# Attention scores from two fp32r parts in the two halves of the TensorE array

## The diff under test

Queries and keys are split into two fp32r parts, high and low, and three products (high-high, low-high, high-low) are stacked in 48 rows, in place of six in 96. ScalarE writes the high part and VectorE subtracts it from the source, straight into the low part; GpSimd has no part in the split. The query parts have one buffer, where they had two. Key heads 0 to 3 stand in rows 0 to 47 of the array's inputs, key heads 4 to 7 in rows 64 to 111, each with its two rows for the maximum behind them. A step now takes two query heads of a key head in the one half and two of another in the other. Each stack is read by two DMAs for each half of the heads, and the maxima are sent by two.

```diff
--- before
+++ after
@@ -51,15 +51,21 @@
-Q_PART = (0, 1, 2, 0, 1, 0)
-K_PART = (0, 0, 0, 1, 1, 2)
+
+Q_PART = (0, 1, 0)
+K_PART = (0, 0, 1)
 TERMS = len(Q_PART)
-Q_RUNS = ((0, 3, 0, 1), (0, 2, 3, 1), (0, 1, 5, 1))
-K_RUNS = ((0, 1, 0, 3), (1, 1, 3, 2), (2, 1, 5, 1))
+Q_RUNS = ((0, 2, 0), (0, 1, 2))
+K_RUNS = ((0, 0, 2), (1, 2, 1))
+WRITTEN = 16 * (len(Q_RUNS) + len(K_RUNS))
 ROWS = TERMS * D
 ROWS_MAX = ROWS + 2
+
+SIDES = 2
+SIDE = P // SIDES
+PAIRS = KV // SIDES
 RSQRT_STEPS = 3 + 3 * NEWTON
...
@@ -163,20 +169,18 @@
         newton = sb("newton", [P, NT])
         xn = sb("xn", [P, ST, E])
-        q_part = sb("q_part", [P, 2, EC, 3, S], BF16)
-        q_rest = sb("q_rest", [P, EC, P])
-        k_part = sb("k_part", [P, 3, S], BF16)
-        k_rest = sb("k_rest", [P, S])
+        q_part = sb("q_part", [P, EC, 2, S], F32R)
+        k_part = sb("k_part", [P, 2, S], F32R)
         ctx_cur = sb("ctx_cur", [P, 2, ST, KV * D])
-        q_stack = sb("q_stack", [ROWS_MAX, 2, H, S], BF16)
-        k_stack = sb("k_stack", [ROWS_MAX, 2, KV, S], BF16)
+        q_stack = sb("q_stack", [P, 2, PAIRS * G, S], F32R)
+        k_stack = sb("k_stack", [P, 2, PAIRS, S], F32R)
         v_aug = sb("v_aug", [P, 2, ST, KV, 32])
-        maxes = sb("maxes", [P, 2, ST, HALF * G])
-        max_part = sb("max_part", [P, ST, 2, HALF * G], BF16)
-        max_rows = sb("max_rows", [2 * HALF * G, S], BF16)
-        probs = sb("probs", [P, 2, ST, G, S])
+        maxes = sb("maxes", [P, 2, ST, SIDES, HALF * 2])
+        max_part = sb("max_part", [P, ST, SIDES, 2, HALF * 2], BF16)
+        max_rows = sb("max_rows", [2 * HALF * G, S], F32R)
+        probs = sb("probs", [P, 2, ST, SIDES, 2, S])
         out_t = sb("out_t", [P, 2, HALF, S])
         rden = sb("rden", [P, HALF * G])
         out_norm = sb("out_norm", [P, 2, HALF * G * D])
...
@@ -274,18 +275,19 @@
                 if n >= 1:
                     write_queries(b, n)
-                sp.wait_ge(k_split, b + 1)
-                for part, _, term, times in K_RUNS:
+                sp.wait_ge(job_read["key"], b + 1)
+                for part, term, times in K_RUNS:
                     sp.dma_start(k_scr[bass.ds(b, 1)].rearrange("o p t s -> p (o t) s")[:, term:term + times],
-                                 k_part[:, part:part + 1].to_broadcast([P, times, S])).then_inc(parts_written, 16)
+                                 k_part[:, part:part + 1].bitcast(F32).to_broadcast([P, times, S])).then_inc(parts_written, 16)
                 if n == 0:
                     write_queries(b, n)
             def write_queries(b, n):
-                sp.wait_ge(q_split, 2 * b + 2)
-                for part, n_parts, term, _ in Q_RUNS:
+                for st in range(ST):
+                    sp.wait_ge(job_read[f"query_{st}"], b + 1)
+                for part, n_parts, term in Q_RUNS:
                     sp.dma_start(q_scr[bass.ds(b, 1)].rearrange("o (c p) t s -> p (o c) t s", p=P)[:, :, term:term + n_parts],
-                                 q_part[:, n % 2, :, part:part + n_parts]).then_inc(parts_written, 16)
+                                 q_part[:, :, part:part + n_parts].bitcast(F32)).then_inc(parts_written, 16)
             def read_stack(b, n, half):
...
@@ -293,24 +295,29 @@
                 if n >= 2 and not isinstance(b, int):
                     free = sp.snap(free)
                 if half == 0:
-                    sp.wait_ge(parts_written, 96 * b + 96)
+                    sp.wait_ge(parts_written, WRITTEN * b + WRITTEN)
                 if n >= 2:
                     sp.wait_ge(scored, free)
-                heads = slice(half * HALF * G, (half + 1) * HALF * G)
-                kvs = slice(half * HALF, (half + 1) * HALF)
-                sp.dma_start(q_stack[0:ROWS, n % 2, heads, :],
-                             q_scr[bass.ds(b, 1)].rearrange("o (h d) t s -> (d t) (o h) s", d=D)[:, heads]).then_inc(stack_ready[half], 16)
-                sp.dma_start(k_stack[0:ROWS, n % 2, kvs, :],
-                             k_scr[bass.ds(b, 1)].rearrange("o (h d) t s -> (d t) (o h) s", d=D)[:, kvs]).then_inc(stack_ready[half], 16)
+                for side in range(SIDES):
+                    rows = slice(SIDE * side, SIDE * side + ROWS)
+                    pairs = slice(half * PAIRS // 2, (half + 1) * PAIRS // 2)
+                    heads = slice(half * PAIRS // 2 * G, (half + 1) * PAIRS // 2 * G)
+                    sp.dma_start(q_stack[rows, n % 2, heads, :].bitcast(F32),
+                                 q_scr[bass.ds(b, 1)].rearrange("o (r h d) t s -> r (d t) (o h) s", r=SIDES, d=D)[side][:, heads]).then_inc(stack_ready[half], 16)
+                    sp.dma_start(k_stack[rows, n % 2, pairs, :].bitcast(F32),
+                                 k_scr[bass.ds(b, 1)].rearrange("o (r h d) t s -> r (d t) (o h) s", r=SIDES, d=D)[side][:, pairs]).then_inc(stack_ready[half], 16)
             def send_max(b, n, half):
                 sp.wait_ge(job_read["max_a" if half == 0 else "max_b"], b + 1)
-                sp.dma_start(q_stack[ROWS:ROWS_MAX, n % 2, half * HALF * G:(half + 1) * HALF * G, :],
-                             max_rows[:]).then_inc(max_sent[half], 16)
+                for side in range(SIDES):
+                    sp.dma_start(q_stack[SIDE * side + ROWS:SIDE * side + ROWS_MAX, n % 2, half * HALF * 2:(half + 1) * HALF * 2, :].bitcast(F32),
+                                 max_rows[side * 2 * HALF * 2:(side + 1) * 2 * HALF * 2].bitcast(F32)).then_inc(max_sent[half], 16)
             for b in range(2):
+                if b == 0:
+                    sp.wait_ge(ones_set, 4)
                 write_parts(b, b)
                 if b == 1:
                     send_max(0, 0, 0)
...
@@ -398,11 +388,13 @@
                 k = 2 * half + st
                 pool.wait_ge(normed, 4 * b + k + 1)
-                cols = slice(half * HALF * G * D, (half + 1) * HALF * G * D)
-                row = x_res[:, bass.ds(ST * b + st, 1), cols].rearrange("p o c -> p (o c)")
-                nc.gpsimd.tensor_tensor(row, row, out_norm[:, st], ALU.add).then_inc(added, 1)
-
-            pool.wait_ge(ones_set, 3)
+                width = PAIRS // 2 * G * D
+                row = x_res[:, bass.ds(ST * b + st, 1), :].rearrange("p o (r c) -> p (o r) c", r=SIDES)
+                row = row[:, :, half * width:(half + 1) * width].rearrange("p r (k e) -> p r k e", e=2 * D)
+                new = out_norm[:, st].rearrange("p (k r e) -> p r k e", r=SIDES, e=2 * D)
+                nc.gpsimd.tensor_tensor(row, row, new, ALU.add).then_inc(added, 1)
+
+            pool.wait_ge(ones_set, 4)
             splitter = Splitter(nc, pool, stage, high_loaded, stage_loaded, weights_split)
             g, u, d = shared_src
             pieces = []
...
@@ -460,15 +444,15 @@
         def _(act):
             def query_high(b, n, st):
                 act.wait_ge(job_done[f"query_{st}"], b + 1)
-                if n >= 2:
-
-                    act.wait_ge(parts_written, 96 * b - 96)
-                nc.scalar.activation(q_part[:, n % 2, :, 0, st * P:(st + 1) * P], job_bank(f"query_{st}", n).rearrange("p (c s) -> p c s", s=P), ACT.Copy).then_inc(q_high[st], 1)
+                if n >= 1:
+
+                    act.wait_ge(parts_written, WRITTEN * b)
+                nc.scalar.activation(q_part[:, :, 0, st * P:(st + 1) * P], job_bank(f"query_{st}", n).rearrange("p (c s) -> p c s", s=P), ACT.Copy).then_inc(q_high[st], 1)
             def key_high(b, n):
                 act.wait_ge(job_done["key"], b + 1)
                 if n >= 1:
-                    act.wait_ge(parts_written, 96 * b)
+                    act.wait_ge(parts_written, WRITTEN * b)
                 nc.scalar.activation(k_part[:, 0], job_bank("key", n)[:, 0:S], ACT.Copy).then_inc(k_high, 1)
             def job(slot, b, n):
...
@@ -558,29 +542,25 @@
             def query_rest(b, n, st):
                 dve.wait_ge(q_high[st], b + 1)
-                if n >= 1 or st == 1:
-
-                    dve.wait_ge(q_split, 2 * b + st)
-                nc.vector.tensor_tensor(q_rest[:], job_bank(f"query_{st}", n).rearrange("p (c s) -> p c s", s=P), q_part[:, n % 2, :, 0, st * P:(st + 1) * P],
+                high, low = (q_part[:, :, part, st * P:(st + 1) * P] for part in range(2))
+                nc.vector.tensor_tensor(low, job_bank(f"query_{st}", n).rearrange("p (c s) -> p c s", s=P), high.bitcast(F32),
                                         ALU.subtract).then_inc(job_read[f"query_{st}"], 1)
             def key_rest(b, n):
                 dve.wait_ge(k_high, b + 1)
-                if n >= 1:
-                    dve.wait_ge(k_split, b)
-                nc.vector.tensor_tensor(k_rest[:], job_bank("key", n)[:, 0:S], k_part[:, 0], ALU.subtract).then_inc(job_read["key"], 1)
+                nc.vector.tensor_tensor(k_part[:, 1], job_bank("key", n)[:, 0:S], k_part[:, 0].bitcast(F32), ALU.subtract).then_inc(job_read["key"], 1)
             def take_max(b, n, k, st, pairs=(0, 1)):
```

(80 more changed lines are left out.)

2 lines of the change are left out of this document (removed).

## The program it belongs to

```python
def _L0_xattn_ref(q, k, v):          # called with layernorm(x), ctx_512, ctx_512
    B, S, E = q.shape                # 8, 256, 512
    H, KV = (NUM_Q_HEADS, NUM_KV_HEADS)   # 32, 8
    D = E // H                       # 16
    G = H // KV                      # 4
    scale = math.sqrt(D)
    qh = q.reshape(B, S, KV, G, D).transpose(0, 2, 3, 1, 4)
    kh = k.reshape(B, S, KV, D).transpose(0, 2, 1, 3)
    vh = v.reshape(B, S, KV, D).transpose(0, 2, 1, 3)
    scores = jnp.einsum('bkgsd,bktd->bkgst', qh, kh) / scale
    weights = jax.nn.softmax(scores, axis=-1)
    out = jnp.einsum('bkgst,bktd->bkgsd', weights, vh)
    return out.transpose(0, 3, 1, 2, 4).reshape(B, S, E)
...
x = x + _L0_xattn_ref(_layernorm(x, axis=-1), ctx_512, ctx_512)
x = x + _L0_ffn_ref(_layernorm(x, axis=-1), ...)
```

## Baseline

| | |
|---|---|
| median of three runs | 811.13 us (810.96 to 813.06) |
| span of the profiled execution | 808.1 us |
| TensorE products, busy | 736.7 us (91%) |
| TensorE weight loads, busy | 559.9 us (69%) |
| VectorE, busy | 475.4 us (59%) |
| ScalarE, busy | 272.6 us (34%) |
| GpSimd, busy | 318.8 us (39%) |
| mean granted TensorE clock | 0.994 of full speed |

### Profiler output for the unedited kernel

One profiled execution on the slowest core, in us unless ns is written; L12 is line 12 of the kernel. 1 busy time (PEld: TensorE's weight loads), 2 busy tenths in 40 slices (PEclk: granted clock), 3 DMA queues, 4 the chain that ended last, 5 costly groups with the idle time before them and its releaser, 6 DMA issues. The chain is left out here.

```text
span 808.1 us, 15620 instructions
## 1 busy us (share of the span) xinstructions
PE 736.7 (91%) x4924; PEld 559.9 (69%) x4925; DVE 475.4 (59%) x963; ACT 272.6 (34%) x398; POOL 318.8 (39%) x323
## 2 busy tenths in 40 slices
PE   1569999999999986899999999999999999699996
PEld 1223444444443344889999999999999999699995
DVE  6998898898899873753443333333333333255554
ACT  1016666666666742232312222222222221111120
POOL 3345345345354412722563166267071500222221
PEclk9999999999999998999999999999999999999999
DMA  8894566667696503651344487677376521234333
GB/s 308 208 301 145 144 174 201 164 177 217 152 291 164 147 1 102 192 166 78 162 147 152 120 251 221 202 246 224 142 224 195 172 84 41 79 95 127 121 125 105
DMA packets 115477, 132.64 MB, mean 164 GB/s; under 512 B 6032, under 2 KB 88464, under 8 KB 115440
## 3 DMA queue, kind: packets, MB, share of 16 engines
q1 hardware_dynamic: 90000, 72.12, 30.7%
q0 software_dynamic: 25440, 60.04, 24.2%
HBM read 82.85 MB, written 49.02 MB: 163 GB/s over the span
## 5 line engine op out<-in xcount | busy, mean ns | idle before, releaser
L504 ACT ACTIVATE probs<-ps_score 128x1024 f32<-128x1024 f32 x128 | 131.1, 1024 | 101.2 <-PE ps_score L868 100.1
L578 DVE TENSOR_REDUCE maxes<-ps_max 128x2 f32<-128x512 f32 x224 | 149.6, 685 | 12.6 <-PE ps_max L856 10.0
L1429 DVE TENSOR_TENSOR hiddena<-ps_ua,gateda 128x352 f32<-128x352 f32 x55 | 28.8, 524 | 172.5 <-ACT gateda L1386 172.5
L856 PE MATMUL ps_max<-k_stack,q_stack 96*128 96x256 bf16 x448 | 87.9, 278 | 6.6 <-DVE maxes L578 3.1
L856 PEld LDWEIGHTS ps_max<-k_stack,q_stack 96*128 96x128 bf16 x448 | 33.7, 97 | 83.9 <-DVE maxes L578 36.3
L1027 POOL TENSOR_TENSOR w_lowa<-stagea,w_higha 128x1408 fp32r<-128x1408 f32 (+2 forms) x32 | 81.4, 2544 | 23.8 <-DMA w_higha<-in_L_ffn_w_gate_dram 23.1
L1386 ACT ACTIVATE gateda<-ps_ga 128x352 f32<-128x352 f32 x55 | 25.6, 465 | 181.0 <-PE ps_ua L1562 181.0
L881 PE MATMUL ps_out<-probs,v_aug 128*32 128x256 f32 x1024 | 81.8, 393 | 4.2 <-ACT out_t L497 4.2
L868 PE MATMUL ps_score<-q_stack,k_stack 98*128 98x512 bf16 x256 | 78.1, 386 | 1.5 <-DVE maxes L583 1.3
L1390 ACT ACTIVATE h_higha<-ps_ha 128x384 fp32r<-128x384 f32 x55 | 27.1, 492 | 102.8 <-PE ps_ha L1571 102.8
L1362 POOL DMA_INDIRECT y_inb<-y_sorted,slots x32 | 30.4, 951 | 74.0 <-DVE resultb L1467 68.5
(11 more groups left out here) (224 smaller groups left out, 1672.0 us busy)
## 6 DMA issues: line engine op xcount, KB each, us to landing
q_stack<-q_scr SPq DMA_DIRECT2D x16, 768.0 KB, 6.0
x_sorted<-zero SPq DMA_DIRECT2D x8, 1280.0 KB, 8.9
x_ina<-x_sorted SPq DMA_DIRECT2D x39, 256.0 KB, 2.7
y_sorted<-to_sorta SPq DMA_DIRECT2D x39, 256.0 KB, 2.1
q_scr<-q_part SPq DMA_DIRECT2D x8, 768.0 KB, 3.6
stagea<-in_L_ffn_w_gate_dram POOLq DMA_DIRECT2D x8, 704.0 KB, 4.9
stagea<-in_L_ffn_w_up_dram POOLq DMA_DIRECT2D x8, 704.0 KB, 5.5
w_higha<-in_L_ffn_w_gate_dram POOLq DMA_DIRECT2D x8, 704.0 KB, 5.8
```

The lines of the kernel that those rows point to most:

```text
L504: nc.scalar.activation(probs[:, k % 2, tc], ps_score[:, tc], ACT.Exp, scale=SCALE).then_inc(exp_done, 1)
L578: nc.vector.tensor_reduce(maxes[:, k // HALF, st, h:h + 2], ps_max[:, pair], AX_X, ALU.max).then_inc(max_taken, 1)
L856: last = nc.tensor.matmul(ps_max[:, pair, j], q_stack[0:ROWS, n % 2, G * k + 2 * pair + j, st * P:(st + 1) * P], k_stack[0:ROWS, n % 2, k, ...
L1429: nc.vector.tensor_tensor(hidden[:, 0:HID], ps_u[:, 0:HID], gated[:], ALU.mult).then_inc(hidden_ready, 1)
```

## Measured

New time over old: 1.124, so slower.

The changed kernel took 915.85 us (median of four runs, 911.55 to 929.13) against 812.1 us (810.96 to 813.78) of the kernel before on the same chip: a ratio of 1.124, 95% interval 1.119 to 1.130. It is slower by about 104 us. The profiled execution of after spans 909.8 us, 101.7 us more than the 808.1 us of before.

What follows compares the result with a forecast made beforehand. TensorE was taken to pace the attention loop, then VectorE once products overlap. Gains of 6 to 8 us over seven batches and 1 to 2 us from splitting were put at 811 less 8, 803 us, 80% between 792 and 818 us.

Steps and rivals of the forecast that it cites:

- the rate of one column per cycle: Attention step: two 512-column score products take 0.44 us of TensorE's 1.55 us, so narrower rows alone gain nothing.
- The strongest rival named: Attention: halves don't overlap, 156 ns fp32r weight loads show in 107 ns products; 21 us over seven batches, 832 us; slower 0.20.
- fp32r streams about as fast: Feed-forward products of 352 columns, read for the attention's: 167 ns each against 147 ns at one column per cycle.
- The halves overlap: Attention step: neighbouring products in the array's two halves overlap, 0.2 to 0.3 us a step less for TensorE.
- The 0.1 us that the forecast took back for each side job: Attention: new changes of array shape around side jobs give back about 0.1 us for each of some nine a batch.
- VectorE would then set the pace: Attention loop: VectorE's reductions stay, busy 44.89 of 50 us, floor 10% below; gain 3 to 4%, 6 to 8 us.
- GpSimd's splitting off the path: First batch: GpSimd's splitting leaves the path and VectorE loses four small steps, a gain of 1 to 2 us.

## Looking back

### Why the prediction was wrong

The forecast was 803 us, a gain of 1%; measured were 915.85 us, 12% slower, outside its range of 792 to 818 us.

- **The main cause: TensorE stays at 1.2 GHz.** The unchanged weighted sum takes 1.08 us for most of the changed attention and 0.64 us before, and a batch takes 48.8 us against 30.8 us. That products over few rows of the array do this is shown without the rest of the change: the kernel before (811 to 812 us), in bf16, with its score and maximum products cut to 48 and 50 rows took 983.9 us, and cut to 66 rows 962.5 us, while the changed kernel with its products spread over 112 and 114 rows took 841.3 us, at full clock. The first two stream the same columns in the same order as the kernel before. Of about 102 us between the two profiled executions, an estimated 72 to 79 us go to the clock: the first seven batches took 89.5 us more than before, of which 11 (seven of 31.5 us, the batch that ran at full clock nearly to its end, less the 209.7 us of before) to 17 us (its loss of 2.4 us, seven times) would be lost at full clock as well. The last batch lost another 8 us, at the lower level for 22 of its 31 us; this is not split.
- **The step that failed: the forecast took the rate of one column per cycle at 2.4 GHz for granted.** It read the rate of 512-column products of 98 rows, and of fp32r products of 128 rows, and carried both over to products of 48 and 50 rows. With 50 rows, in bf16, two 512-column products took 0.86 us where it had read 0.44 us. The clock was not among the things that the change could move, although the trace of before shows both levels: the sum took 1.08 us at 62 us and 0.64 us at 64.5 us. The strongest rival named had two parts, halves that don't overlap and fp32r weight loads that show in the maximum products, 21 us together; the first was not what happened, the second is near what fp32r costs, as the next point says.
- **"fp32r streams about as fast" was mis-sized.** The forecast divided the busy time of 73 fp32r products of the feed-forward, 167 ns for 352 columns, set it beside 147 ns at one column per cycle, and put the difference at nothing. Read from one start to the next the same products are 159 ns apart (16 of them from 500.14 to 502.68 us), 12 ns over; for six products a step that is 0.07 us. Neither reading gives what was measured at full clock with the changed products over the whole array, without overlap: 1.71 us a step against 1.55 us, and 20 us over seven batches, close to the 21 us of the rival. Of the 0.16 us, 0.11 us lie in the two maximum products behind the weighted sum, where a weight load takes 188 ns and took 97 ns in bf16; that the load is what delays them fits, but was not tested by itself.
- **The halves overlap, as forecast.** Products in the two halves start within 0.01 us of each other. With the products of the kernel before put into the two halves, in bf16 and at full clock, steps without a side job went from 1.55 to 1.27 and 1.39 us, where the forecast said 0.2 to 0.3 us, and a batch from 30.7 to 29.4 us. The 0.1 us that the forecast took back for each side job was too little: there a step with a job took 2.02 us, 1.99 us before, and in the changed kernel at full clock 2.25 us, so that it gained nothing.
- **That VectorE would then set the pace could hold only at full clock.** There it was busy for 24.2 of 25.6 us in the changed kernel, but in the same 14 steps of before it was busy for 24.4 of 25.6 us as well, so that they had little to gain. At the lower level it was busy for 27.2 of 48.9 us and waited for TensorE, 87.7 us in all.
- **GpSimd's splitting off the path** brought nothing that can be seen: the first weighted sum came at 63.7 us, before at 62.2 us. The forecast had 1 to 2 us of gain there. In the steady loop GpSimd's busy time fell from 13.3 to 7.9 us a batch; no run tells what that alone is worth.

The Trainium skill's page "TensorE: Matmul & The Clock Gate", section "What's actually happening", says that a gate sets the engine's clock, at one of two levels, by how busy the engine has been. The two levels agree with this trace (0.50 and 1.00, sums of 1.08 and 0.64 us). That a busy engine gets the full clock does not agree: with 66 rows in the score and maximum products TensorE was busy for all of the 51.8 us of a batch and stayed at the lower level. The same page of the Trainium skill, section "The mechanism", says that products in different row groups of the array run at once; this trace agrees (starts at 186.03 and 186.04 us).

In the changed attention TensorE had three waits of 1.9 to 2.6 us, for the context's DMA or for VectorE, and the clock fell during each or within 2 us behind it, for 17 to 72 us. With the products over the whole array a wait of 2.2 us was followed by no fall, and one of 1.7 us by a fall of 3.4 us. In bf16 in two halves the clock fell 2.5 us behind a wait of 0.65 us and stayed down for 188 us. So with few rows in the products the clock took far longer to come back in these traces.

Not settled: why some executions with half-filled products rise to full clock for a while, whether the waits cause the falls, and whether the numbers multiplied, and not only the rows that hold them, play a part.

### What to carry to other kernels

Before halving the rows of the products that fill most of TensorE's time, look for a piece of unchanged TensorE work to serve as a ruler for the clock, and reckon with losing the full clock: in bf16 the overlap was worth 1.3 us a batch at full clock, and the loss of the clock cost 15 (29.4 against 44.4 us); in the changed kernel a batch lost 18. If narrower stacks are wanted, try the plain form first, the kernel as it is with fewer rows in its products; that is a small edit, and here it showed a loss larger than the change's own. And when products of another type look about as fast, read their rate from start to start, multiply the difference by the products in a step, and try them in the place where they will stand, behind the weighted sum here.

### What the runs showed of the hardware

- Six products a step of 48 to 50 or of 66 rows, with the weighted sums and the side jobs unchanged, went with 1.2 GHz until 464 and 432 us, in the last batch, though TensorE was busy without a gap in the steady batches; with 96 and 98 rows in bf16, or 112 and 114 in fp32r, it rose at 64 and 69 us and stayed up in the attention but for 3.4 us.
- Rows of 48 and 34 spread over the two halves went with both levels (up at 73, down at 128, up at 316 us); with 48 and 50 rows in one half the clock never rose in the steady batches. One execution of each was profiled.
- In the two halves a step without a job took 1.97 us at the lower level, in one half 2.83 us: there the overlap is worth 0.86 us, at full clock 0.16 to 0.28 us.
- A kernel between the two is unsteady: the one with whole maxima and halved scores ran at 34.2 or 51.5 us a batch within one execution, and four executions spread from 866 to 941 us. The changed kernel's four, 911.6 to 929.1 us, spread more than the 811.0 to 813.8 us of before.
- The clock shown ahead of a trace's first listed change is full speed even where the engine runs at half: 1.00 over 109 to 157.9 us, where sums take 1.08 us.
- A weight load of 128 columns has a mean of 97 ns in bf16 and 188 ns in fp32r at full clock, in the same place of the step. Products of 352 columns in fp32r start 159 ns apart in a steady stream at full clock.
